# Two dense FFN stages run by two blocks of 512 tokens, with the attention between them cut into pieces beside the dense units of the other block

### What does this kernel compute?

```python
# stage 3, mixture of experts: 16 experts of width 176, a shared one of 704
shared = _silu_mul(x @ shared_gate_up.T, SI) @ shared_down.T
shared = shared * jax.nn.sigmoid(x @ shared_gate_vec.T)
def step(acc, ew):
    w_gu, w_d, cw = ew
    h = _silu_mul(x @ w_gu.T, I)
    return (acc + h @ w_d.T * cw[:, None], None)
...
# stage 4, attention: 16 sequences of 64 tokens, 64 keys each, 16 heads
q = _nan_clean(proj(hs, Wq, bq, S)); k = _nan_clean(proj(at, Wk, bk, T)); v = _nan_clean(proj(at, Wv, bv, T))
scores = jnp.clip(scores, -50.0, 50.0)
...
delta = _nan_clean(ctx @ Wo.T + bo)
delta = (delta - mu) / jnp.sqrt(var + EPS_LN) * ln_gamma + ln_beta
...
# stage 5, transform FFN: hidden width 1024
hidden = jax.nn.silu(up_gate) * up_lin
hidden = fwht(hidden)
out = jnp.einsum('bsh,dh->bsd', hidden, W2)
# each stage
x = x + jnp.tanh(g) * stage(_layernorm(x))
```

### Which lines change?

Stage 3 now runs its 28 chunks for tokens 0 to 511 and then again for tokens 512 to 1023; stage 5 runs its 8 chunks for each block in the same way. A unit is again one chunk for one block of 512, so the number of units is unchanged, but each chunk is loaded, copied and split once per block. Attention of block 0 is cut into steps, one beside each of the last 28 units of stage 3; attention of block 1 goes beside the first 8 units of stage 5, three steps a unit. The score matmuls write two half tiles into one pair of banks per block. The cleaning of keys and values takes 5 steps a piece instead of 7 and stands three steps a unit in the first 28 units. The loops are written out instead of being hardware loops.

```diff
@@ SyncE: loads
-                    for c in range(2):
-                        if l == 7:
...
-                        else:
-                            sp.wait_ge(f["up_lo"], i * 2 + (c - 1))
-                        if l == 3:
-                            sp.wait_ge(f["down_lo"], i * 2 + (c - 1))
+            for n in range(FF[3]):
+                if n >= 2:
+                    sp.wait_ge(f3["up_lo"], n - 1)
+                    sp.wait_ge(f3["down_lo"], n - 1)
+                sp.dma_start(wring[:, n % 2, 0:W1COLS], w1_in[n % C1]).then_inc(f3[f"land{n % 2}"], 16)
+            for n in range(FF[5]):
+                if n < 2:
+                    sp.wait_ge(f3["up_lo"], FF[3] - 1 + n)
+                    sp.wait_ge(f3["down_lo"], FF[3] - 1 + n)
+                else:
+                    sp.wait_ge(f5["up_lo"], n - 1)
+                sp.dma_start(wring[:, n % 2, 0:W2COLS], w2_in[n % C2]).then_inc(f5[f"land{n % 2}"], 16)
@@ GpSimd
+            def up_lo(g):
+                l, n = chunk_of(g)
+                pool.wait_ge(Fs[l]["up_hi"], n + 1)
+                pool.tensor_tensor(WL[:, n % 2, 0:W2COLS], wring[:, n % 2, 0:W2COLS], WH[:, n % 2, 0:W2COLS],
+                                   ALU.subtract).then_inc(Fs[l]["up_lo"], 1)
+                pool.wait_ge(Fs[l]["up_lo"], n + 1)
+            def down_lo(g):
+                l, n = chunk_of(g)
+                pool.wait_ge(Fs[l]["down_hi"], n + 1)
+                pool.tensor_tensor(WL[:, n % 2, W2COLS:W1COLS], down_weights(l, n), WH[:, n % 2, W2COLS:W1COLS],
+                                   ALU.subtract).then_inc(Fs[l]["down_lo"], 1)
...
+            up_lo(0)
+            down_lo(0)
+            up_lo(1)
+            for n in range(FF[3] + FF[5]):
+                l, u = chunk_of(n)
+                if l == 5 and u < C2:
+                    attention_4(1, 3 * u)
+                if n + 2 < FF[3] + FF[5]:
+                    up_lo(n + 2)
+                if l == 5 and u < C2:
+                    attention_4(1, 3 * u + 1)
+                if n + 1 < FF[3] + FF[5]:
+                    down_lo(n + 1)
@@ TensorE
+            def attention_4(h, s):
+                if s == 0:
+                    back_to_tokens(3, h)
+                elif s in (3, 4):
+                    layernorm_T_pair(4, 2 * h + s - 3)
+                elif s == 5:
+                    xT_ready(4, 4 * h + 4)
+                    projection_T(kc(L("wq2")), xT, h, 2 * h)
+                elif 7 <= s < 23:
+                    t, part = 4 * h + (s - 7) // 4, (s - 7) % 4
+                    if part == 0:
+                        scores_4(t)
...
+            up_3(0)
+            for n in range(FF[3]):
+                if n + 1 < FF[3]:
+                    up_3(n + 1)
+                else:
+                    gate_5(0)
+                    linear_5(0)
+                down_T(3, n)
+                if n >= C1:
+                    attention_4(0, n - C1)
+            for n in range(C2):
+                if n + 1 < C2:
+                    gate_5(n + 1)
+                attention_4(1, 3 * n)
+                if n + 1 < C2:
+                    linear_5(n + 1)
+                attention_4(1, 3 * n + 1)
+                down_T(5, n)
+                attention_4(1, 3 * n + 2)
+            for e in range(24, 27):
+                attention_4(1, e)
@@ ScalarE
+            def split_unit_begin(l, n, bank):
+                f, g = Fs[l], n + (FF[3] if l == 5 else 0)
+                act.wait_ge(f["up"], n + 1)
...
+                nc.scalar.activation(sbuf_s[:, n % 2, :], ps[:, bank, :], ACT.Silu).then_inc(f["act"], 1)
+                if g + 2 < FF[3] + FF[5]:
+                    up_hi(g + 2)
+            def split_unit_down(l, n):
...
+                if g + 1 < FF[3] + FF[5]:
+                    down_hi(g + 1)
+            def split_unit_end(l, n):
+                f = Fs[l]
+                act.wait_ge(f["h"], n + 1)
+                copy(HH[:, n % 2, :], sbuf_h[:, n % 2, :]).then_inc(f["h_hi"], 1)
@@ VectorE
+            for n in range(FF[3]):
+                unit_3(n)
+                if n >= C1:
+                    attention_4(0, n - C1)
+            for n in range(C2):
+                hidden_5(n)
+                attention_4(1, 3 * n)
+                attention_4(1, 3 * n + 1)
+                remainder(5, n)
+                attention_4(1, 3 * n + 2)
```

More of the change, by code:

```diff
@@ L212, in flamingo_kernel @@
         ident = E("ident")
+        P4 = early[:, 0:2048].rearrange("p (a n) -> p a n", a=2)
+        junk4, oN4, oT4 = (late[:, n * HALF:(n + 1) * HALF].rearrange("p (a n) -> p a n", a=2) for n in range(3))
+        cm = late[:, 3 * HALF:4 * HALF].bitcast(I32)
         w2h = kpair[:, 0:C2 * D]
         s3 = probs_r[:, :, :].rearrange("p a n -> p (a n)")
-        s5 = kpair_r[:, 4096:8192]
-        WH, WL, HH = ({l: r[:, a:b].rearrange("p (c n) -> p c n", c=2) for l, r in ((3, s3), (5, s5))}
+        WH, WL, HH = (s3[:, a:b].rearrange("p (c n) -> p c n", c=2)
                       for a, b in ((0, 2 * W1COLS), (2 * W1COLS, 4 * W1COLS), (4 * W1COLS, 4 * W1COLS + 2 * HALF)))
@@ new lines, in _ @@
+            sp.wait_ge(f5["up_lo"], FF[5])
+            for c in range(2):
+                sp.dma_start(wring[:, c, 0:2 * W3COLS], w3_in[c]).then_inc(f7[f"land{c}"], 16)
+            with sp.Fori(1, E3 // 4) as i:
+                for c in range(2):
+                    sp.wait_ge(f5["up_lo"], i * 2 + (FF[5] + c - 1))
+                    sp.wait_ge(f5["down_lo"], i * 2 + (FF[5] + c - 1))
+                    sp.dma_start(wring[:, c, 0:2 * W3COLS], w3_in[bass.ds(i * 2 + c, 1)].rearrange("o p n -> (o p) n")
+                                 ).then_inc(f7[f"land{c}"], 16)
@@ new lines, in attention_4 @@
+            def attention_4(h, s):
+                a, t0 = A[4], 4 * h
+                if s in (2, 3):
+                    for t in (t0 + 2 * s - 4, t0 + 2 * s - 3):
+                        ln_rsqrt(4, t)
+                if s == 5:
+                    pool.wait_ge(ln_xn, ln_tile(4, t0 + 3) + 1)
+                    xs = x[:, t0:t0 + 4, :]
+                    pool.tensor_tensor(xs, xs, R("beta2").unsqueeze(1).to_broadcast([P, 4, D]), ALU.add).then_inc(a["beta"], 1)
+                for i in range(4):
+                    t = t0 + i
+                    if s == 11 + 4 * i:
+                        pool.wait_ge(a["dvar"], t + 1)
+                        ch.link(pool.tensor_scalar(ve[:, t:t + 1], mv[:, t, 1:2], rs[:, 1:2], 1e-5, ALU.mult, ALU.add))
+                        ch.link(pool.tensor_tensor(rstd[:, t:t + 1], ve[:, t:t + 1], mhalf[:, 0:1], ALU.pow))
+                        pool.tensor_tensor(rstd[:, t:t + 1], rstd[:, t:t + 1], rs[:, 0:1], ALU.mult).then_inc(a["drstd"], 1)
+                    if s == (13 + 4 * i if i < 3 else 24):
+                        ln_rsqrt(5, t)
@@ L393, in _ @@
             rms_0(NT)
[L394 to L457, removed]
-                            o = Vp[r, :, j, h, 0:16]
-                            pool.tensor_tensor(o, o, bias.unsqueeze(1).to_broadcast([S, B, 16]), ALU.add).then_inc(
-                                A[4]["v_bias"], 1)
-                        pool.wait_ge(A[4]["v_bias"], 8 * h + 10)
-                    split_weights(3, C1, first=False)
-                if l == 6:
-                    squares_6(k_tok, 0)
-                    squares_6(q_tok, NT)
@@ new lines, in _ @@
+            ln(1)
+            pool.wait_ge(s_late, 16)
+            pool.wait_ge(A[0]["sc_full"], 2 * NT)
+            src, dst = L("w2f"), w2h
+            for stage in range(3):
+                n = (1 << stage) * D
+                u = src.rearrange("p (a two n) -> p a two n", two=2, n=n)
+                v = dst.rearrange("p (a two n) -> p a two n", two=2, n=n)
+                for k, op in enumerate((ALU.add, ALU.subtract)):
+                    pool.tensor_tensor(v[:, :, k, :], u[:, :, 0, :], u[:, :, 1, :], op).then_inc(w2_bf, 1)
+                pool.wait_ge(w2_bf, 2 * stage + 2)
+                src, dst = dst, src
@@ new lines, in _ @@
+            for k in range(4):
+                pool.wait_ge(Fs[3]["x_hi"], k + 1)
+                q = slice(k * D, (k + 1) * D)
+                pool.tensor_tensor(XL[:, k, :, :], xT[:, :, q], XH[:, :, q], ALU.subtract).then_inc(Fs[3]["x_lo"], 1)
+            up_lo(0)
[11 more added lines that the diff above has]
+                    down_lo(n + 1)
+                if l == 3 and n < C1:
+                    if n < 6:
+                        for k in range(3 * n, 3 * n + 3):
+                            value_bias(k)
+                elif l == 3:
+                    attention_4(0, n - C1)
+                elif u < C2:
+                    attention_4(1, 3 * u + 2)
+                    if u == C2 - 1:
+                        for e in range(24, 27):
+                            attention_4(1, e)
+                        block_diagonal(Vq, 8, False)
+                elif C2 + 3 <= u < C2 + 7:
+                    ln_rsqrt(6, u - C2 - 3)
@@ L467, in _ @@
```

(256 more changed lines are left out.)

470 lines of the change are left out of this document (171 added, 299 removed).

### What does the profiler show before the change?

The page is one execution under the profiler, slowest core; times in us unless marked ns, Lnnn a source line. Parts: engine busy times, 40 slices in busy tenths (PEclk is TensorE's granted clock), DMA queues, the critical chain, the costliest instruction groups (busy, mean ns, idle before and its releaser), DMA issues.

```text
span 911.1 us, 15540 instructions
## 1 busy us (share of the span) xinstructions
PE 780.0 (86%) x5472; PEld 591.4 (65%) x5472; DVE 573.9 (63%) x1230; ACT 383.6 (42%) x738; POOL 242.1 (27%) x358
## 2 busy tenths in 40 slices
PE   4988768588999999999967884999673999899996
PEld 3666635356777777777754663788563996666764
DVE  4879433772566676666665788233786346388885
ACT  2453111246333333333352121343336423499995
POOL 5101510355222222222225125021420130033430
PEclk9989779689999999999986555899885558999999
DMA  9500000001111111111020000010000000011111
GB/s 368 179 2 1 1 1 0 1 1 36 35 36 51 52 35 52 40 47 52 17 58 23 2 1 0 13 35 23 1 1 1 5 14 12 1 35 35 37 33 47
DMA packets 10762, 31.46 MB, mean 35 GB/s; under 512 B 1432, under 2 KB 2608, under 8 KB 10104
## 3 DMA queue, kind: packets, MB, share of 16 engines
q1 hardware_dynamic: 10568, 29.72, 10.3%
q0 software_dynamic: 144, 1.05, 0.3%
HBM read 29.71 MB, written 1.05 MB: 34 GB/s over the span
## 4 chain that ended last, share of the span: by engine, by line
PE 61%; DVE 18%; ACT 12%; issue 6%; POOL 2%; DMA 1%; ACTq 1%; DVEq 0%; POOLq 0%
PE ps L491 57%; ACT kpair_r L983 3%; ACT act_s L1251 3%; DVE x L1357 3%; DVE xn L1279 2%; DVE st L1360 2%; DVE probs L1392 1%; DVE mx L1391 1%; ACT kpair L1207 1%; DMA x<-x_dram 1%; PE ps L505 1%; PE ps L534 1%; ACT vpair L983 1%; POOL mid_t L389 1%; DVE mv L1361 1%
## 5 line engine op out<-in xcount | busy, mean ns | idle before, releaser
L491 PE MATMUL ps<-qT_r,probs_r 128*128 128x512 f32 x640 | 185.2, 394 | 4.2 <-DVEq L1363 3.1
L491 PEld LDWEIGHTS ps<-qT_r,probs_r 128*128 128x128 f32 x640 | 120.9, 189 | 30.8 <-issue 3.2
L1080 ACT ACTIVATE act_s<-ps 128x512 f32<-128x512 f32 x72 | 43.0, 598 | 122.1 <-PE ps L491 122.1
L491 PE MATMUL ps<-probs_r 128*128 128x512 f32 x224 | 90.4, 444 | 2.4 <-DVE hid_h_r L1462 2.4
L1570 DVE TENSOR_TENSOR mid_t<-act_s,ps 128x512 f32<-128x512 f32 x56 | 38.5, 687 | 73.7 <-ACT act_s L1080 73.7
L346 POOL TENSOR_SCALAR ve<-mv 128x1 f32<-128x1 f32 x64 | 16.0, 250 | 206.7 <-DVE mv L1361 202.1
L491 PE MATMUL ps<-xn_r,probs_r 128*128 128x512 f32 x224 | 68.9, 389 | 0.0
L491 PE MATMUL ps<-kpair_r,probs_r 128*128 128x512 f32 x192 | 64.8, 446 | 1.5 <-DVE kpair_r L1771 1.5
L983 ACT ACTIVATE probs_r<-hid_h 128x512 fp32r<-128x512 f32 x56 | 35.4, 633 | 66.8 <-DVE hid_h L1578 66.8
L368 POOL TENSOR_TENSOR probs_r<-wring,probs_r 128x512 fp32r<-128x512 f32 x28 | 36.4, 1299 | 101.5 <-ACT probs_r L983 101.4
L491 PEld LDWEIGHTS ps<-vpair,probs 128*64 128x64 f32 x1024 | 51.1, 206 | 8.1 <-issue 7.2
(11 more groups left out here) (258 smaller groups left out, 1608.3 us busy)
## 6 DMA issues: line engine op xcount, KB each, us to landing
wring<-w_dram SPq DMA_DIRECT2D x28, 384.0 KB, 3.1
wring<-w_dram SPq DMA_DIRECT2D x24, 256.0 KB, 2.7
late<-late_dram SPq DMA_DIRECT2D x1, 5243.0 KB, 26.7
rows<-rows_dram SPq DMA_DIRECT2D x1, 1316.5 KB, 13.8
ctxT<-ctxT_dram SPq DMA_DIRECT2D x2, 512.0 KB, 8.9
x<-x_dram POOLq DMA_DIRECT2D x1, 1024.0 KB, 8.2
ctx<-ctx_dram SPq DMA_DIRECT2D x1, 1024.0 KB
out_dram<-x SPq DMA_DIRECT2D x8, 128.0 KB, 1.9
```

Source lines behind the costliest of these rows:

```text
L491: return pe.matmul(o, lhsT, rhs, start=start, stop=stop, skip_group_check=True)
L1080: nc.scalar.activation(sbuf_s[:, k % 2, :], ps[:, bank(k), :], ACT.Silu).then_inc(f["act"], 1)
```

### How long did it take before?

| | |
|---|---|
| median of 3 runs | 913.5 us |
| profiled execution | 913.01 us, span 911.1 us, mean granted TensorE clock 0.865 |
| TensorE busy | 780.0 us, 86% of the span |
| VectorE busy | 573.9 us, 63% |
| ScalarE busy | 383.6 us, 42% |
| GpSimd busy | 242.1 us, 27% |
| chain that ended last, by engine | TensorE 61%, VectorE 18%, ScalarE 12%, issue 6% |
| stage 4 (attention) | about 464 to 578 us of the span |

### Did it help?

Change in run time: +7.2%.

The kernel after the change takes 978.36 us (median of 4 runs, 976.86 to 979.11) against 913.52 (4 runs too, 910.05 to 913.54): ratio 1.0718, 95% interval 1.0689 to 1.0746, so +7%. The profiled execution has a span of 976.7 us against 911.1.

The account below looks back on a forecast made before the run. The prediction took a once-per-unit weight-ring loop of 6.1 us, above TensorE's 4.3, to bound the expert stage: +101 us there, 60 less in attention and transform FFN, net +41, 954 us. It predicted 952 us, range 915 to 985.

Parts of the forecast that it names:

- down remainder: Expert stage: GpSimd writes the remainder of the previous chunk's down weights once per unit, 0.74 us.
- The loop: Expert stage: the two-slot weight ring's cycle runs once per unit, 6.1 us against TensorE's 4.3, adding 101 us over 56 units.
- landing: Expert stage: a weight chunk's load arrives 3.0 us after SyncE issues it, once per unit.
- up copy: Expert stage: ScalarE copies the up part of a landed chunk once per unit, 0.62 us.
- up remainder: Expert stage: GpSimd writes the remainder of the chunk's up part once per unit, 1.30 us.
- issue and hand-offs: Expert stage: SyncE issues the next load about 0.2 us later, and passing work between engines takes about 0.3 us a unit.
- Block 0's attention beside the last 28 expert units: Late expert units: this attention fits into TensorE's idle 1.8 us of each unit.
- Attention and transform FFN: After the expert stage: 114 + 65 = 179 us before, 124 - 5 = 119 after, 60 less.
- The 5 us less at the end: End of the kernel: about 5 us saved, counted in the 119 us for attention and transform FFN.
- The 92 us: First eight transform units with block 1's attention: about 80 us instead of 32, then 12 for the last normalisation.
- chain of "some 12 us": Block 1's attention, each of four tiles: scores, clamp, exp, values, normalise, transpose, project in sequence, some 12 us.
- The way to the other side: Expert stage: next chunk lands before its copy is due, units near 4.5 us, +11 instead of +101, about 864 us; faster 0.11.

### Why was the prediction right, and what it mis-sized?

**The cause of the slowdown is a loop of waits through the two-slot weight ring.** Since each chunk of expert weights now serves one unit instead of two, the steps "chunk lands, ScalarE copies its up part, GpSimd writes that remainder and then the down remainder of the chunk before, SyncE loads the next" must run once per unit. In the trace one turn is 0.64 + 1.28 + 1.07 + 2.82 us and hand-offs, 6.11 us, against the 4.3 us that TensorE needs (its 89 matmuls in 20 us, 19 a unit). The expert stage grew from 239.2 to 347.4 us. With a third slot and nothing else altered the kernel took 908.8 us instead of 978.4; with every load of that stage from the third on made twice it took 1143.4 us. The prediction forecast slower, for this reason and by this sum: 952 us in a range of 915 to 985, measured 978.4. The point was 26 us low; its sum gives 954. The sum was too low in each of its three parts, by 7 us in the expert stage, 10 in attention and transform FFN and 7 ahead of them, so the right direction owes nothing to errors that cancel.

**The loop: 6.1 us a unit forecast, 6.25 to 6.38 measured; +101 us forecast, +108 measured.** Of the terms of the loop, three held: landing 3.0 and 3.1, up copy 0.62 and 0.64, up remainder 1.30 and 1.29. The mis-sized one is the down remainder: 0.74 us was read from the kernel before, and its median in the new one is 1.07 us. In part this was offset: issue and hand-offs were put at 0.5 us and are 0.30 in the turn above. The down remainder now falls together with VectorE's own subtraction: in one turn VectorE ran until 303.00 us and GpSimd, started at 302.54, ended at 303.60, 0.60 us after it. Where the kernel was altered so that the down part of a chunk is copied and split before the up part of the next, VectorE was held back by the longer subtraction, 1.75 us instead of 0.70. Without this mutual delay the turn would be about 5.8 us (an estimate: 6.11 less 0.33), still above 4.3, so the delay lengthens the loop but does not make it the limit. The Trainium skill, page "SBUF — State Buffer", section "SBUF: two separate sides", calls the port pair of VectorE and GpSimd an exclusive lock that also takes a VectorE operation with two inputs in SBUF, against a GpSimd operation that reads SBUF; both traces agree but for about 0.14 us: whoever starts second ends 0.53 to 0.60 us after the first, where alone it takes 0.70 (VectorE) or 0.74 us (GpSimd).

**Block 0's attention beside the last 28 expert units: right while the loop binds.** The forecast was that it fits into TensorE's idle 1.8 us a unit. The halves of the stage took 175.1 and 172.3 us, the second for 27 units, so 6.25 and 6.38 us a unit: 0.13 us a unit for it. With the third slot the idle time is gone and the price shows: 148.4 us instead of 117.6, with TensorE busy 19.93 of 20 us. Attention moved beside dense units there is not free but costs its TensorE work, some 31 us for half of a stretch that took 114.

**Attention and transform FFN: -60 us forecast, -50 measured.** About half of the 10 us lies between the dense stages: all of the 114 us there were to go, and from the last expert unit to the first transform unit 5.2 us are left. Most of the rest lies in the transform FFN. Its first eight units, with attention and the last normalisation, were to take 92 us instead of 32 and took 95.6; for the second eight no change was forecast, and seven of them, from the ninth unit to the sixteenth, took 28.7 us before and 29.1 after. The 5 us less at the end came as forecast (274.3 to 269.3). The 92 us rest on a chain of "some 12 us" for a tile, for which the prediction shows no row, and no run tests whether that chain paces these units.

**The part ahead of the expert stage: 0 forecast, +7.2 us measured.** The instructions there were taken as unchanged. All the kernels built on the change reach the first expert unit 4 to 7 us later, the one with the third slot at 228.4 us. TensorE does the same 1,350 matmuls up to there, but is busy 176.2 us for them instead of 165.5, at a mean granted clock of 0.81 instead of 0.86. The windows before, then after:

```profile
0.00:222.90 222.90, 165.46 (x1350) 117.17 (x1350) 127.68 (x327) 73.23 (x180) 67.53 (x110) 0.86 0.16 60
```

```profile
0.00:230.10 230.10, 176.17 (x1350) 124.87 (x1350) 127.95 (x329) 73.42 (x179) 60.72 (x99) 0.81 0.16 57
```

So the lower clock goes with the lost time; why it was lower no run isolated, and that stays open.

**The way to the other side did not happen.** It had the next chunk land before its copy is due and gave 864 us. ScalarE waited for a landing 50 times in the stage, 188.6 us in all. Even with the third slot, where landings are hardly waited for any more (3.3 us), the kernel takes 908.8 us, 0.8% below the one before as it ran beside it (916.9 us): the saving, 47 us there in attention and transform FFN, is nearly used up by +37 us in the expert stage (276.2 instead of 239.2) and +5 us ahead of it.

### What carries over to other kernels?

Before a chunk is made to serve fewer units, follow one slot of its ring through every engine in program order, from landing to the next load, and add the durations of one turn. Then see how many units a turn may last. With two slots it could be two; here it was one, because the last step on a chunk (its down remainder) stands behind a step that needs the next chunk landed (that chunk's up remainder), so the turn of 6.1 us had to fit into a unit of 4.3. A busy share does not show this (GpSimd was 34% busy); the chain of waits does. One more slot (908.8 us), or an order in which no step of a chunk stands behind the next chunk (927.3 us), lets the turn last two units, but a reordering is only as good as the new neighbours it gives to VectorE's and GpSimd's two-input operations.

### What did the hardware show?

- Two-input operations of VectorE and GpSimd on SBUF ran nearly one after the other, whichever started first: VectorE's 0.70 us became 1.20 us beside a GpSimd subtraction of 0.73 and 1.75 us beside one of 1.32, and GpSimd's 0.74 became 1.07. In the trace the second one's row starts at once and is long, with no wait before it that names the other. With a third slot the kernel took 908.8 us, with the new order of copies and remainders besides it 921.9, and TensorE's waits for VectorE's remainder grew from 2.3 to 14.5 us.
- A ScalarE table load takes 1.283 us in every row. The Trainium skill, page "ScalarE: Activation LUTs", section "What ACT_TABLE_LOAD costs", gives the same 1283 ns. It adds a drain of about 1380 ns for each switch to another set, which these rows don't show: an exponential ends at 613.86 us, the load starts at 613.87 and the silu at 615.17. The change brought fourteen more loads (20 instead of 6, 18 us of ScalarE). Without sixteen of the 20, and without the exponential that called for them, the kernel after was 3 us of 978 faster by the medians and 6 by the ratios, hardly clear of the noise.
- TensorE's granted clock stayed at 1.00, its 2.4 GHz level, in the expert window 340 to 360 us although TensorE was busy only 14.85 of 20 us; in the mixed transform window, 640 to 660 us, busy 15.33, it was 0.83 on average.
